# POOL's sums placed beside VectorE's reads of PSUM, and the second head's queries taken a slot earlier

**Trace summary.** How to read it: one execution, slowest core, us unless ns; L and a number is a source line. 1 busy time by engine, 2 the same in 40 slices (tenths; PEclk the granted TensorE clock), 3 DMA queues, 4 the chain that set the end, 5 groups by cost and what they waited for, 6 DMA issues and landing times.

```text
span 1664.0 us, 29071 instructions
## 1 busy us (share of the span) xinstructions
PE 1548.4 (93%) x7572; PEld 1093.7 (66%) x7572; DVE 1283.6 (77%) x3031; ACT 861.6 (52%) x1950; POOL 464.8 (28%) x598
## 2 busy tenths in 40 slices
PE   6989999999999999999999999999988999999997
PEld 6856656656656656656656656656656887888886
DVE  6879899899889989989989989989985454444413
ACT  4446656656656656655665665665652332222211
POOL 0234334334334334334334434434430000000000
PEclk9989999999999999999999999999998999999999
DMA  8632322232232222232232232232233211010000
GB/s 276 226 105 62 79 71 60 71 79 60 65 86 60 68 82 60 66 84 60 63 87 60 61 90 60 60 82 68 61 89 105 76 45 51 0 50 0 23 4 25
DMA packets 110225, 119.91 MB, mean 72 GB/s; under 512 B 36976, under 2 KB 80112, under 8 KB 110192
## 3 DMA queue, kind: packets, MB, share of 16 engines
q1 hardware_dynamic: 109904, 118.71, 25.2%
q10 hardware_dynamic: 288, 0.79, 0.2%
HBM read 97.36 MB, written 22.02 MB: 72 GB/s over the span
## 4 chain that ended last, share of the span: by engine, by line
PE 35%; DVE 35%; issue 21%; ACT 4%; DVEq 2%; DMA 2%; SPq 1%; ACTq 1%
PE banks L394 9%; PE banks L396 9%; PE banks L395 9%; DVE w_pos L970 8%; DVE above L962 6%; DVE below L958 5%; DVE negmax L1204 4%; DVE ctx L1108 4%; DVE qe_lo L924 3%; ACT qe_hi L672 2%; PE banks L472 2%; DVE w_n L947 2%; ACT prob L794 1%; PE banks L474 1%; PE banks L475 1%
## 5 line engine op out<-in xcount | busy, mean ns | idle before, releaser
L775 ACT ACTIVATE prob_t<-banks 128x512 f32<-128x512 f32 x512 | 305.3, 597 | 283.1 <-PE banks L483 283.0
L794 ACT ACTIVATE prob<-banks,negmax 128x512 f32<-128x512 f32 x512 | 354.4, 692 | 161.7 <-DVE negmax L1204 161.7
L1204 DVE TENSOR_REDUCE negmax<-banks 128x1 f32<-128x512 f32 x512 | 349.1, 682 | 75.4 <-PE banks L396 75.3
L891 POOL TENSOR_TENSOR w_neg<-below,w_neg 128x256 f32<-128x256 f32 x396 | 326.9, 825 | 31.1
L483 PE MATMUL banks<-ident,prob 128*128 128x128 f32 x2048 | 310.9, 274 | 18.9 <-ACT prob_t L775 18.8
L483 PEld LDWEIGHTS banks<-ident,prob 128*128 128x128 f32 x2048 | 250.9, 141 | 105.6 <-ACT prob_t L775 40.4
L970 DVE TENSOR_TENSOR w_pos<-w_pos,above 128x256 f32<-128x256 f32 x462 | 289.2, 626 | 7.0
L394 PE MATMUL banks<-kv_lo,qe_hi 128*128 (+1 forms) x512 | 257.2, 502 | 0.9 <-DVE qe_lo L924 0.9
L891 POOL TENSOR_TENSOR w_neg<-below,minus 128x256 f32<-128x256 f32 x66 | 48.5, 735 | 691.9 <-DVE above L962 691.9
L497 PE MATMUL banks<-prob_t,c_now 128*64 128x512 f32 x1024 | 233.8, 598 | 0.0
L396 PE MATMUL banks<-kv_hi,qe_hi 128*128 (+1 forms) x512 | 202.0, 395 | 0.0
(11 more groups left out here) (123 smaller groups left out, 2205.7 us busy)
## 6 DMA issues: line engine op xcount, KB each, us to landing
m_now<-m_rows SPq DMA_DIRECT2D x64, 512.0 KB, 3.4
inv_sum<-inv_row SPq DMA_DIRECT2D x128, 128.0 KB, 3.2
w_in<-w_ffn_dram SPq DMA_DIRECT2D x66, 128.0 KB, 3.0
dq<-w_out SPq DMA_DIRECT2D x66, 128.0 KB, 2.7
m_rows<-m_st SPq DMA_DIRECT2D x16, 512.0 KB, 3.4
c_now<-c_rows SPq DMA_DIRECT2D x64, 128.0 KB, 4.0
dq_in<-dq SPq DMA_DIRECT2D x22, 256.0 KB, 2.8
wn_in<-wq_nope_dram SPq DMA_DIRECT2D x16, 256.0 KB, 3.5
```

The costliest lines, as they stand in the source:

```text
L775: act.activation(m["prob_t"][:, u, s, :, t * P:(t + 1) * P], bank(4 + tau % 2).rearrange("p (j q) -> p j q", j=TB), ACT.Copy).then_inc(pro ...
L794: act.activation(m["prob"][:, tau, :], bank(tau % 4), ACT.Exp, bias=m["negmax"][:, tau:tau + 1], accum_out=m["rowsum"][:, u, tau:tau + 1]) ...
L891: pool.tensor_tensor(m["w_neg"][:, :], m["below"][:, i, :], m["minus1"][:, :] if i == 0 else m["w_neg"][:, :], ALU.add).then_inc(pool_step, 1)
L1204: dve.tensor_reduce(m["negmax"][:, tau:tau + 1], bank(tau % 4), AX_X, ALU.max, negate=True).then_inc(max_done, 1)
```

**Old kernel.**

- time, median of 3 runs: 1664.78 us (1662.93 to 1668.81)
- the profiled execution: 1666.67 us, span 1664.0 us
- granted clock of TensorE, mean: 0.988
- PE busy: 1548.4 us, 93%
- DVE busy: 1283.6 us, 77%
- ACT busy: 861.6 us, 52%
- POOL busy: 464.8 us, 28%
- chain of waits: PE 35%, DVE 35%, issue 21%, ACT 4%

**Task.**

```python
x = x + layernorm(attention(layernorm(x)))   # 32 heads, queries over a latent of 192, keys and values over one of 64
x = x + layernorm(ffn(layernorm(x)))

def nf4_quant_dequant(w):
    flat = w.reshape(-1, 64)
    absmax = max(abs(flat), axis=1)
    normalized = flat / where(absmax == 0, 1, absmax)
    bounds = (NF4_CODE[:-1] + NF4_CODE[1:]) * 0.5
    return (NF4_CODE[searchsorted(bounds, normalized)] * absmax).reshape(w.shape)

h = silu(x @ dq(w1).T) * (x @ dq(w2).T)      # 1376 hidden
out = h @ dq(w3).T
```

**Patch.** POOL's first add of a chunk waits for a new semaphore that DVE raises with the last compare but one. From chunk 2 on, most of POOL's further sums wait for an add or a negmax of DVE, and the product waits for the next chunk's maximum. In every step `queries_hi` of the second head comes after the exponential of slot 0 and `queries_lo` in slot 1 ahead of the chunk's maximum; before, this was one slot later in all steps but the first two, and in those two `queries_lo` came behind the chunk's maximum.

```diff
-                    if tau == (0 if early else 1):
+                    if tau == 0:
                         queries_hi(2 * n + 1, 1, u)
...
-            def chunk(n, u):
+            def chunk(n, u, beside=None):
                 for i in range(NEG):
                     if i == 0:
-                        pool.wait_ge(above_done, n + 1)
+                        pool.wait_ge(below_done, n + 1)
+                        after(pool, chunk_done, n)
+                    if beside is not None:
+                        beside(n - LEAD, i)
                     after(pool, pool_step, (NEG + 1) * n + i)
-                    if i == 0:
-                        after(pool, chunk_done, n)
                     pool.tensor_tensor(m["w_neg"][:, :], m["below"][:, i, :],
                                        m["minus1"][:, :] if i == 0 else m["w_neg"][:, :], ALU.add).then_inc(pool_step, 1)
+                if beside is not None:
+                    beside(n - LEAD, NEG)
                 pool.wait_ge(added, (POS - 1) * (n + 1))
                 pool.wait_ge(pool_step, (NEG + 1) * n + NEG)
                 pool.tensor_tensor(m["w_neg"][:, :], m["w_neg"][:, :], m["w_pos"][:, u, :], ALU.add).then_inc(pool_step, 1)
+                if beside is not None:
+                    beside(n - LEAD, NEG + 1)
                 pool.wait_ge(pool_step, (NEG + 1) * n + NEG + 1)
...
+            def beside_max(step, i):
+                added_at = (POS - 1) * (step + LEAD)
+                if i in (1, 2, 4):
+                    pool.wait_ge(added, added_at + (0, 1, 3, 0, 6)[i])
+                elif i == 3:
+                    pool.wait_ge(max_done, 8 * step + 7)
+                elif i == 5:
+                    pool.wait_ge(max_done, 8 * step + 9)
+                elif i == 8:
+                    pool.wait_ge(scaled, 4 * (step + LEAD) + 5)
+
+            def beside_end(step, i):
+                if i <= 4:
+                    beside_max(step, i)
...
-            with pool.Fori(1, NCH // 2) as i:
+            for n in range(LEAD, 2 * LEAD):
+                chunk(n, n % 2, beside_max)
+            with pool.Fori(LEAD, NCH // 2 - 1) as i:
                 for u in range(2):
-                    chunk(2 * i + u, u)
+                    chunk(2 * i + u, u, beside_max)
+            chunk(NCH - 2, 0, beside_max)
+            chunk(NCH - 1, 1, beside_end)
...
                     to = m["w_pos"][:, u, :] if i == 0 else m["above"][:, i - 1, :]
                     last = dve.tensor_scalar(to, m["w_n"][:, :], BOUNDS[NEG + i], STEPS[NEG + i], ALU.is_gt, ALU.mult)
+                    if i == POS - 2:
+                        last.then_inc(below_done, 1)
                 last.then_inc(above_done, 1)
...
                     if tau == 1:
+                        queries_lo(2 * n + 1, 1, u)
                         chunk_max(c, u)
                         chunk_guard(c, u)
-                    if tau == (1 if early else 2):
-                        queries_lo(2 * n + 1, 1, u)
```

More of the change, by code:

```diff
@@ L199, in block_kernel @@
         chunk_in, chunk_out = ([sem(f"{n}{u}") for u in range(2)] for n in ("chunk_in", "chunk_out"))
-        scaled, above_done, added, pool_step, chunk_done = (
-            sem(n) for n in ("scaled", "above_done", "added", "pool_step", "chunk_done"))
+        scaled, below_done, above_done, added, pool_step, chunk_done = (
+            sem(n) for n in ("scaled", "below_done", "above_done", "added", "pool_step", "chunk_done"))
         m_loaded, c_loaded, wv_loaded = (
```

**Estimate beforehand.** The prediction took DVE's chain through the adds, then PE's wait for qe_lo, as the path; about 1.1 us x 62 steps = 68 us, discounted to 60 for PE's limit, gave 1605 us, range 1578 to 1645.

**Outcome.** The edit saved 7.2% of the run time.

| | before | after |
|---|---|---|
| time, median | 1666.8 us (1662.93 to 1669.81, 4 runs) | 1546.27 us (1544.02 to 1546.87, 4 runs) |
| the profiled execution | 1666.67 us, span 1664.0 | 1546.77 us, span 1545.0 |
| granted clock of TensorE, mean | 0.988 | 0.988 |
| PE busy | 1548.4 us, 93% | 1501.0 us, 97% |
| DVE busy | 1283.6 us, 77% | 1189.5 us, 77% |

The ratio is 0.9276, 95% interval 0.9251 to 0.930: 120.5 us faster. Of these, 116 us come between the first and the last ctx (1121.4 us before, 1005.4 us after), so nearly all lies in the attention steps.

A forecast was written before the change was run, and what follows sets the result against it.

The forecast's parts named there:

- the two places named: In the attention loop: DVE's adds into w_pos beside POOL's adds, and PE's wait for qe_lo before the next queries.
- it still brushes one add; I count 0.8 to 0.9 us a step as kept: Attention loop: each released POOL add, 0.8 us against negmax's 0.68, overlaps one DVE add; 0.8 to 0.9 us a step saved.
- POOL's company: Attention loop: POOL adding right across DVE's adds into w_pos, costing up to 1.6 us a step.
- that wait should nearly go ... I keep 0.2 to 0.3 us: PE's next-query matmuls wait 0.68 us a step for qe_lo; earlier queries nearly remove it, 0.2 to 0.3 us saved.
- two pieces on one path: Attention step: DVE's compares, adds, negmax and ctx, then PE's values and next queries; savings add to about 1.1 us.
- The way to slower that was priced: ctx and queries_lo grow 0.3 us each beside POOL, adds stay 631 ns: 0.4 us a step net, 1690 us; slower 0.08.

**Why the prediction was wrong.**

The forecast was 60 us less, 1605 us with a range of 1578 to 1645; measured were 120.5 us less, 1546.3 us. The direction held, and the gain came from the two places named, but both terms of the sum were too small: 0.8 to 0.9 us a step for the adds, where 1.35 came, and 0.2 to 0.3 for the queries, where 0.5 came on top of the first and 0.9 without it.

**The main cause.** DVE's seven adds of a chunk read two operands from SBUF, and where one of POOL's sums was running when such an add began, the add waited for it. With POOL's sums released by single instructions of DVE, the adds fell from 631 to 420 ns in the mean (407 at least and 849 at most before, 414 and 426 after), 1.48 us in a step of about 17.9. With only this part of the change the kernel took 1576.7 us, 90 us less; taking the second head's queries a slot earlier as well gave the other 30. The wait shows in the ends: in the trace of before, all 258 adds that began with more than 0.15 us of a sum to go ended 0.28 or 0.29 us behind that sum, whether they took 0.66 or 0.85 us.

**The failed step: "it still brushes one add; I count 0.8 to 0.9 us a step as kept".** The forecast took 1.6 us a step as the cost of POOL's company and left about half of it in place, because a released sum of 0.8 us would outlast a negmax of 0.68 and touch an add. The sums did touch adds, at both ends, and it cost the adds nothing. At its start: an add that starts at 794.86 with POOL's sum beginning at 794.99 keeps 0.43 us, and POOL's sum stretches from about 0.73 to 0.89 us. At its end: an add that starts at 794.41, with 0.13 us of a sum to go, takes 0.42. Only an add that begins well inside a sum is slow. With three of POOL's sums released one add later, so that they are running when an add begins, two adds in each step took about 0.66 us again, with the same number of sums, and the kernel took 1552.1 us. So all of the 1.48 us was to be had. The row of before that could have told it: adds of 405 ns stood beside adds of 850 ns in a block of sums almost without a gap, so overlap as such did not lengthen an add.

The Trainium skill, page "SBUF — State Buffer", section "SBUF: two separate sides", says that DVE and GpSimd (POOL here) share a port pair under an exclusive lock: of a DVE instruction with two SBUF inputs and a GpSimd instruction that reads SBUF, the one that starts first holds it for its whole length and the other blocks. By that rule the second to arrive waits; the traces agree in both orders (0.66 us for the add that comes second, 0.43 for the one that comes first). The wait that they show is 0.13 us shorter than what was left of the first instruction by its row (0.24 us where 0.37 was left), which is why the brush at a sum's end is free.

**The second undersized step: "that wait should nearly go ... I keep 0.2 to 0.3 us".** The wait did go, from 8.2 us in twelve steps to none. It was worth more than its row said: in one step of each trace, PE's stretch from the matmuls of the values to those of the next queries took 2.90 us before and 1.90 after, 1.00 us less, where the row names 0.65 us of waiting. About 0.25 us is overlap with the transposes ahead, which a matmul that waits doesn't have, and 0.10 us is in the values' own matmuls (1.12 us against 1.02). The forecast deducted for ACT's copy of prob_t coming later and for other waits of PE; after the change PE showed no wait in the steps. With the queries moved alone the kernel took 1606.7 us, 60 us less or 0.90 us a step; on top of POOL's ties the move was worth 30 us.

**What was right: two pieces on one path, and an end at PE.** DVE from the compares to ctx, then PE from the values to the next queries, set the length of a step, as the forecast had it. But the pieces are not independent: shorter adds alone cut PE's wait for qe_lo from 8.2 to 3.0 us in twelve steps, so that the adds' 1.48 us gave 1.35 us of step. Together the two parts could not give 1.35 + 0.90 us, as PE became the limit at 16.0 us: with 1.8 us of DVE's work a step taken out of the changed kernel as well, the time from the first ctx to the last stayed the same to within 0.1 us (1005.5 against 1005.4). The forecast named this limit and discounted 8 us for it. The two parts together give 30 us less than the 150 they give singly, by this limit and by the wait they share, but the limit lies far below where the forecast stopped.

**The way to slower that was priced** did not occur: ctx went from 1034 to 1049 ns and queries_lo from 746 to 749 ns, where 0.3 us each had been priced. These read one tensor from PSUM and one from SBUF. For queries_lo this is a comparison with and without POOL: before, the second head's had none of POOL's work beside it and took 0.75 us, and now both heads' have. For ctx it isn't, as POOL's join and product already ran beside it before.

**What stays open.** The earlier release of POOL's first sum was not run alone. With six of the seven sums cut to one column, in the order of before, the kernel took 1595.2 us, 18 us more than with all of POOL's ties, and the first add of each chunk took 0.66 us; 0.24 us in each of 63 steps would be 15 of the 18 us.

**What to carry to other kernels.**

Where DVE and POOL share work in SBUF, look at the least and the longest of one DVE group and not at its mean: 405 beside 850 ns in one group says that some of its instructions wait behind POOL, and the difference is what placement can win in full. Release each POOL instruction from the DVE instruction just ahead, so that it arrives during DVE's last two-operand instruction and runs beside reads of PSUM. Before adding up savings on one path, find what bounds the sum: the time that the engine with the most work loses in a step. Here PE lost 1.90 us in a step of 17.91, and both parts together took all of it. Take that loss from the spacing of starts (a stretch that ends in a wait against the same instructions where nothing waits) and not from idle time: PE's idle time before was 1.16 us a step, and the step became 1.90 us shorter.

**What the runs showed of the hardware.**

- A DVE add of 128x256 f32 with both inputs in SBUF takes 414 to 426 ns when it starts before POOL's sum or in its last 0.13 us, about 660 ns when it starts 0.36 us into one, and about 850 ns when it starts 0.28 us into one that itself had been held up, as in the trace of before:

```profile
823.34 0.41 DVE L970 TENSOR_TENSOR w_pos<-w_pos,above 128x256 f32<-128x256 f32 x1
823.50 0.85 POOL L891 TENSOR_TENSOR w_neg<-below,w_neg 128x256 f32<-128x256 f32 x1
...
823.78 0.85 DVE L970 TENSOR_TENSOR w_pos<-w_pos,above 128x256 f32<-128x256 f32 x1
```

- The held add ends a fixed time behind the sum: 824.63 against 824.35 in these rows, 797.40 against 797.11 in the kernel with three sums released later, 795.61 against 795.33 in the one with six sums cut to one column. So does a held sum behind the add: 824.35 against 823.75 here and 795.88 against 795.29 in the changed kernel, 0.6 us.
- The holding goes both ways, and its price in these kernels is unequal: POOL's sum grew by about 0.16 us (0.73 to 0.89) behind the rest of an add, an add by 0.24 to 0.43 us behind the rest of a sum. POOL had slack in every step and DVE had little, so the exchange was nearly free.
- negmax, reading PSUM alone, isn't held: in the trace of before, from 200 us on, the 231 that had POOL's work beside more than half of their length took 678 ns in the mean, the 189 that had none 687 ns.
